# Layer norm's reciprocal deviation by logarithm and exponential on ScalarE, with one hand-loaded table set

**Trace summary.** One profiled execution on the slowest core, in us unless ns is written; L12 is line 12 of the kernel. 1 busy time (PEld: TensorE's weight loads), 2 busy tenths in 40 slices (PEclk: granted clock), 3 DMA queues, 4 the chain that ended last, 5 costly groups with the idle time before them and its releaser, 6 DMA issues. The chain is left out here.

```text
span 287.1 us, 7176 instructions; the slowest of 8 cores (284.7 to 287.1 us)
## 1 busy us (share of the span) xinstructions
PE 244.3 (85%) x2782; PEld 157.1 (55%) x2782; DVE 202.6 (71%) x317; ACT 170.3 (59%) x404; POOL 122.0 (43%) x148
## 2 busy tenths in 40 slices
PE   0895799988987799947989999989798999999982
PEld 0564656555754566615666666655657655656430
DVE  1276869899999444684889998945449978888222
ACT  1286536666654735843775765584343577777780
POOL 3091849999961221341888889430000001111111
PEclk9999579999999999998999999999999999999998
DMA  6800000000003300000000320000115450000100
GB/s 151 265 12 0 2 0 5 1 2 2 2 2 75 77 0 2 0 0 0 2 3 3 75 67 13 2 3 0 36 40 119 110 122 3 22 19 21 24 12 18
DMA packets 6897, 9.43 MB, mean 33 GB/s; under 512 B 1840, under 2 KB 3920, under 8 KB 6864
## 3 DMA queue, kind: packets, MB, share of 16 engines
q1 hardware_dynamic: 6416, 8.20, 11.8%
q10 hardware_dynamic: 448, 0.79, 1.0%
HBM read 3.06 MB, written 0.52 MB: 12 GB/s over the span
## 5 line engine op out<-in xcount | busy, mean ns | idle before, releaser
L827 POOL TENSOR_TENSOR kbx<-k,cst 64x1024 fp32r<-64x1024 f32 x30 | 62.6, 2089 | 19.2 <-ACT k L643 16.0
L657 ACT ACTIVATE ex<-ps 128x512 f32<-128x512 f32 x64 | 34.9, 602 | 25.4 <-PE ps L532 23.9
L734 DVE TENSOR_REDUCE mneg<-ps 128x8 f32<-128x512 f32 x64 | 42.4, 685 | 9.9 <-PE ps L511 8.8
L1149 DVE TENSOR_REDUCE m<-ps 128x1 f32<-128x512 f32 x64 | 39.9, 676 | 10.0 <-PE ps L1040 9.9
L1040 PE MATMUL ps<-rop,lop 127*128 127x512 f32 (+1 forms) x128 | 41.5, 437 | 1.9 <-ACT ex L1224 0.9
L1224 ACT ACTIVATE ex<-ps 128x512 f32<-128x512 f32 x64 | 34.7, 604 | 5.6 <-PE ps L1040 5.5
L1238 POOL TENSOR_TENSOR tmp<-nd,rcp 128x128 f32<-128x128 f32 x7 | 3.2, 458 | 79.3 <-DVE rcp L1165 79.3
L359 PE MATMUL ps<-cst 128*128 128x128 f32 x168 | 26.5, 300 | 8.0 <-DMA cst<-shape_constants 8.0
L753 DVE RECIPROCAL rden<-ps 128x256 f32<-128x256 f32 x16 | 28.0, 1750 | 7.4 <-PE ps L552 6.3
L511 PE MATMUL ps<-kbx,qm 128*128 128x512 f32 x64 | 26.6, 460 | 4.8 <-DVE mneg L734 4.7
L359 PEld LDWEIGHTS ps<-cst 128*128 128x128 f32 x168 | 24.7, 211 | 10.8 <-DMA cst<-shape_constants 7.9
(11 more groups left out here) (123 smaller groups left out, 404.4 us busy)
## 6 DMA issues: line engine op xcount, KB each, us to landing
kbx<-bmq SPq DMA_DIRECT2D x4, 256.0 KB, 4.5
kbx<-bmq SPq DMA_DIRECT2D x8, 128.0 KB, 3.3
lop<-hi SPq DMA_DIRECT2D x6, 128.0 KB, 2.3
rop<-hi SPq DMA_DIRECT2D x6, 128.0 KB, 2.4
cst<-shape_constants SPq DMA_DIRECT2D x1, 752.0 KB, 12.5
xa<-x_dram ACTq DMA_DIRECT2D x2, 256.0 KB, 8.3
byk<-biases_dram SPq DMA_DIRECT2D x4, 128.0 KB, 9.7
xq<-xb SPq DMA_DIRECT2D x32, 16.0 KB, 1.8
```

The source lines that it names most:

```text
L657: nc.scalar.activation(ex[:, b, i, :], ps[:, EXP_BANKS[i], :], ACT.Exp).then_inc(a_exp, 1)
L734: nc.vector.tensor_reduce(mneg[:, b, NH * t:NH * t + NH], ps[:, 2 + at % 2, :].rearrange("p (h m) -> p h m", h=NH), AX_X, ALU.max, negate= ...
L827: nc.gpsimd.tensor_tensor(pairs(kbx, b, a)[r], k32[r, b].unsqueeze(2).broadcast_to([64, 2, NH, WTOK]), head8[r].unsqueeze(1).unsqueeze(3). ...
L1149: nc.vector.tensor_reduce(m16[:, i % 2, nb, half:half + 1], ps[:, m % 3, :], AX_X, ALU.max).then_inc(n_red, 1)
```

**Starting point.**

| | before |
|---|---|
| median of 3 runs | 288.85 us (288.84 to 288.94) |
| the profiled execution: its own time | 288.92 us |
| the profiled execution: span of its slowest core | 287.1 us (cores 284.7 to 287.1) |
| PE busy | 244.3 us (85%) |
| VectorE (DVE) busy | 202.6 us (71%) |
| ScalarE (ACT) busy | 170.3 us (59%) |
| GpSimd (POOL) busy | 122.0 us (43%) |
| table loads on ScalarE | 13, 16.7 us, mean 1283 ns |
| granted TensorE clock, mean over the cores' spans | 0.972 to 0.980 |

**Task.**

```python
def layernorm(x, g, b, eps=1e-05):
    mu = x.mean(-1, keepdims=True)
    var = ((x - mu) ** 2).mean(-1, keepdims=True)
    return (x - mu) * jax.lax.rsqrt(var + eps) * g + b

t = layernorm(t, pe_g, pe_b)
# in each of the two blocks
h = layernorm(x, n1g, n1b)
...
attn = jax.nn.softmax(attn, axis=-1)
...
h2 = layernorm(x, n2g, n2b)
x = x + (jax.nn.gelu(h2 @ f1w + f1b, approximate=False) @ f2w + f2b)
```

**Change tried.**

`deviations` writes the logarithm of variance plus eps instead of its square root, and a second ScalarE activation, the exponential of -0.5 times that, writes `rs`, which VectorE's reciprocal (`invert`) wrote before. `table` no longer issues a small activation but the load itself; one set holds exponential and logarithm, another GELU. Of 13 loads 9 remain. All calls of `invert` are gone.

```diff
+EXP_AND_LN, GELU = 6, 10
...
         def deviations(act, n, h):
             act.wait_ge(s_var[h], n + 1)
-            nc.scalar.activation(sd[:, h], pvar(n, h), ACT.Sqrt, bias=const("eps")).then_inc(s_sd[h], 1)
+            nc.scalar.activation(sd[:, h], pvar(n, h), ACT.Ln, bias=const("eps")).then_inc(s_sd[h], 1)
+            act.wait_ge(s_sd[h], n + 1)
+            nc.scalar.activation(rs[:, h], sd[:, h], ACT.Exp, scale=-0.5).then_inc(s_rstd[h], 1)
...
-        def invert(dve, n, h):
-            dve.wait_ge(s_sd[h], n + 1)
-            nc.vector.reciprocal(rs[:, h], sd[:, h]).then_inc(s_rstd[h], 1)
...
-        loads = itertools.count()
-
-        def table(func):
-
-            n = next(loads)
-            nc.scalar.activation(warm[:, n:n + 1], const("eps"), func)
+        def table(number):
+
+            nc.scalar.add_instruction(mybir.InstLoadActFuncSet(name=nc.get_next_instruction_name(), act_func_set_id=number))
...
# att_scalar, the last unit of a block and what follows
                 if u == end - 1:
-                    table(ACT.Sqrt)
                     deviations(act, mlp, 0)
                 sums_copy(u, b)
-            table(ACT.Gelu)
+            table(GELU)
             for f in range(2):
                 gelu(act, blk, 0, f)
-            table(ACT.Sqrt)
+            table(EXP_AND_LN)
...
# att_vector, the end of a block
             reciprocals(end - 2, 0)
-            invert(dve, mlp, 0)
             residual(end - 3)
             normalised(dve, mlp, 0, hn)
...
# ScalarE's program
+            table(EXP_AND_LN)
             act.wait_ge(s_const, CONST_LOADED)
-            table(ACT.Sqrt)
             for n in range(2):
                 for h in range(HALVES):
                     squares(act, n, h)
...
-            table(ACT.Exp)
             act.wait_ge(s_rest, 16)
...
-            table(ACT.Gelu)
+            table(GELU)
 
             def second_half(step):
                 if step == 0:
                     for f in range(2):
                         gelu(act, 0, 1, f)
-                    table(ACT.Sqrt)
+                    table(EXP_AND_LN)
                 elif step == 1:
                     squares(act, 3, 1)
                 else:
                     kept(act, 3, 1, xa)
                     deviations(act, 3, 1)
-                    table(ACT.Exp)
```

More of the change, by code:

```diff
@@ L1 @@
-import itertools
 from contextlib import ExitStack
@@ L227, in build @@
         rs = sb("rs", [P, HALVES, P])
-        warm = sb("warm", [P, 16])
         ge = sb("ge", [P, 2, 2, HALF])
@@ L1514, in _ @@
             attention_onehots(dve)
-            for h in range(HALVES):
-                invert(dve, 0, h)
             dve.wait_ge(s_wts, 16)
@@ L1523, in _ @@
                 fold_vector(dve, blk)
-            for h in range(HALVES):
-                invert(dve, 1, h)
             for blk in range(2):
@@ L1531, in _ @@
             att_vector(dve, 0, UNITS0, xa, 2, lambda step: None)
-            invert(dve, 3, 0)
             normalised(dve, 3, 0, xa)
-            invert(dve, 2, 1)
             def second_half(step):
@@ L1540, in second_half @@
                     mlp_residual(dve, 0, 1)
-                elif step == 2:
-                    invert(dve, 3, 1)
-                else:
+                elif step == 3:
                     normalised(dve, 3, 1, xa)
@@ L1547, in _ @@
             split(dve, 0)
-            invert(dve, 4, 1)
             normalised(dve, 4, 1, hn)
```

**Predicted.** At each attention block's end TensorE was taken to wait for a layer norm's reciprocal deviation, behind a table load and square root. 288.85 - 1.4 - 1.4 - 0.2 = 285.85 us; predicted 285.9 us, 8 in 10 between 284.8 and 287.3.

**After the run.** The kernel now needs 1.7% less time.

| | before | after |
|---|---|---|
| median | 288.89 us (288.84 to 289.31, 4 runs) | 284.25 us (284.25 to 284.67, 4 runs) |
| span, slowest core of the profiled execution | 287.1 us | 282.4 us |
| span, mean of the eight cores | 286.15 us | 280.99 us |

The ratio is 0.9832, with a 95% interval of 0.9813 to 0.9852: 4.6 us faster. The forecast was 285.9 us, in a range of 284.8 to 287.3 us.

The account below looks back on a forecast made before the run.

Parts of the forecast that it names:

- The blocks' ends: End of each attention block: TensorE's whole 1.41 us idle in front of the factors goes, 1.4 us won at each.
- The start: ScalarE is the limit: two pairs delay bias copies about 0.6 us, two more follow, the 1.28 us load goes: about zero.
- The second half's norm: Norm at 207.44 us: only 0.16 us of TensorE idle before its factors, dummy matmuls fill the rest; 0.2 us won, once.
- Between the blocks: Between the two attention blocks: dummy matmuls hide the change wholly, so little is won.
- The strongest way to slower: Start's dependent pairs add 2 us, less the 1.28 us load, and blocks' ends win nothing: 289.6 us; slower given 0.05.

**Why the prediction was right in its direction and missed its range.**

The measured time is 284.25 us, 4.6 us below before; 2.95 us were forecast. The main cause of the gain is what was forecast: at each attention block's end, the layer norm's reciprocal no longer stands in VectorE's queue behind the reciprocal of the softmax sums, and no table load stands ahead of it on ScalarE. These two ends give 1.48 and 1.47 us. Of the 1.6 us that the forecast's sum (1.4, 1.4 and 0.2 us) lacks, the start has 1.14 us, the second half's norm 0.23 us and the two ends 0.15 us, in the mean of the cores.

- The blocks' ends, forecast at 1.41 us each because TensorE's whole idle in front of the factors would go: right. The idle went from 1.41 us to none, and the factors now start 0.07 us ahead of the end that the trace gives the matmuls in front of them. Both halves of the change are needed for it. With the load alone back the two ends cost 0.6 to 0.7 us each and the kernel took 285.1 us; with the reciprocal alone back on VectorE and no load, all of the 1.41 us came back and the kernel took 287.3 us. The forecast's estimate of 0.75 us for the pair of logarithm and exponential measured 0.73 us. The Trainium skill's page "ScalarE: Activation LUTs", section "What ACT_TABLE_LOAD costs", gives 186 ns + 0.833 ns per column, and 93 ns for a bias by pointer: an estimate of 0.39 and 0.29 us for 128 columns; the trace has 0.363 and 0.310 us, close to it. The Trainium skill's page "ScalarE activation tables: per-element evaluation and per-set limits", section "What a function is on this engine", says that two functions in one set need no switch; the trace agrees, the exponential starting 0.02 us behind the end of the logarithm (188.51 to 188.53 us).
- The start, forecast at "about zero": this is the step that failed. It gave a gain of 1.14 us (mean of the cores, from the first square root or logarithm to TensorE's first attention step), and with the whole start put back the kernel took 285.3 us, 1.05 us more. The forecast set the load of 1.28 us against 0.6 us for the first two pairs and as much again for the other two. The load was priced too low, and what the reciprocals' absence gives back was left out. From the first square root or logarithm on, in the mean of the cores, ScalarE lost 0.36 us to the first two pairs and 0.68 us to the other two, close to the forecast's 1.2 us together. But it won 0.67 us at the second norm, where it had been waiting: on the slowest cores 1.97 us passed from that norm's first squares to the square root, and 1.13 us pass to the logarithm, since norm 0's products come earlier on VectorE without the reciprocals ahead of them, and TensorE's next steps with them. And it won 1.53 us at the load: with its one-element activation the load had put 1.42 us between two copies that now overlap by 0.11 us. Put back alone, the load cost 1.45 us of the stage, which then took 14.63 us, 0.49 us more than with the roots, the reciprocals and the load all back: the pairs without the load's removal lose. With the roots and reciprocals kept and the load moved behind what TensorE waits for, 0.54 us of the stage came back; then VectorE's chain ended last, and the other 0.42 us need the reciprocals gone from VectorE. So the start's gain too takes both halves of the change.
- The second half's norm, forecast at 0.2 us from TensorE's idle of 0.16 us: 0.43 us. The mechanism was right, the size off. The idle of 0.16 us is counted to the end that the trace gives the dummy matmuls; the factors that no longer wait start 0.16 us ahead of that end (202.84 against 203.00 us) and take 1.06 us instead of 1.16 us. The factors began 1.90 us behind the first variance matmul (205.54 to 207.44 us) and now begin 1.57 us behind it (201.27 to 202.84 us). No run of its own tested this step.
- Between the blocks, forecast as hidden by dummy matmuls: right, nothing was gained there: from the first block's GELU to the second block's first attention step 12.27 us before and 12.28 us after, in the mean of the cores.
- The strongest way to slower, a start in which the dependent pairs add 2 us, and products held by VectorE's other reciprocal: neither came. The pairs added 1.04 us, and the second norm's shorter wait gave most of it back. At the second block's end the norm's product now starts 0.29 us after VectorE came free of that reciprocal and the residual, and it waits for TensorE.

What stays open: the load put back alone in the start cost 3.0 us in time and 1.45 us in its stage. In the mean of the cores the span was 2.25 us longer, of which 0.9 us stand in the first unit of attention behind that stage; the rest lies in the slowest core, which was 2.35 us above the mean, against 1.4 us in the changed kernel. The granted clock over that unit was 0.52 to 0.57 on six of the eight cores, where the unit took 12.0 to 13.0 us, and as low (0.57 and 0.59) on two cores of the changed kernel. With dummy matmuls in the idle ahead of the unit the clock still fell within it on seven cores, and the time was 286.5 us with an interval that overlaps. So the lower clock goes with the longer unit, but what made it fall on more cores isn't shown.

**What to carry to other kernels.**

A wait that ends in a short step of an engine can be a wait for that engine's queue: look at what stands in the queue in front of the step before pricing the step. Here the long table load hid a queue that ended 0.2 us later, and with the load out and the reciprocal left in its place the blocks' ends took as long as before. Where an in-order engine gets more work and loses a load, follow the chain of all engines through the stage: work added where the engine waits anyway costs less than its duration, as in the start here, where four pairs cost ScalarE 1.04 us and an earlier second norm gave 0.67 us of it back.

**What was not expected of the hardware.**

The same stage, with the same instructions, differed between cores and executions by the granted clock. TensorE's first unit of the first block (from its first attention step to the first softmax exponential) took 10.6 us on some cores and 12.0 to 12.4 us on others, in the kernel before (10.63 to 12.39 us) as in the changed one (10.63 to 12.40 us, three cores between), after TensorE had idled 3.0 and 2.3 to 2.5 us; behind 3.7 to 4.0 us of idle, with the start's load put back, it reached 13.04 us. In these three kernels, from 2 us into that stretch on, the granted clock read 0.80 to 0.82 where the unit took 10.6 us and 0.52 to 0.56 where it took 12.0 us and more, near the lower of the two levels (1.2 of 2.4 GHz).

How low the clock was is not all, though. With dummy matmuls in the idle, one core had the full clock throughout and took 10.64 us, no less than cores with 0.84 over the unit, whose clock had fallen 1.7 to 2.8 us into it. Four cores had 0.85 over the unit and took 11.5 to 11.7 us: there the clock fell 6.6 to 7.8 us into it. So what the lower clock costs depended on where in the unit it lay.

Since the slowest core sets the time, a delay in front of such a stage can cost more than its own length, and the median of the same kernel before moved by some tenths from one set of runs to the next (288.89, 289.20 and 289.22 us).
